# Attends interleaved with transposes, logs of counts moved ahead of the exponents, and the normalisation on ScalarE, in a one-layer language-model tower

## The diff under test

Six things, in one edit. (1) The Ln of the counts, ten of which stood between the exponents of steps 0 to 9, are all done during the score phase. (2) The prologue is reordered: tiles 0 and 1 gather their rows in four quarters, each as soon as its quarter of the scores is stored; the values are placed at step 4, the preparation of Wp and Wf is cut into quarters, the fixing of counts into pairs. (3) In TensorE's main loop a step no longer runs its four transposes first and then its attends; each attend is followed by one transpose. (4) POOL adds the bias in the step of the statistics. (5) `xn` is made by ScalarE (scale and bias) instead of DVE. (6) POOL makes the bias for that, `nmr`.

```diff
-    B_AT = XL_AT + 1
+    B_AT = ST_AT
...
-    COUNTS_EARLY = 6
-    FIX_B, FIX_C = 10, 17
-    WP_AT, TERN_AT = 11, 15
+    FIX_AT = {6: 1, 20: 2, 32: 3, 44: 4, 56: 5, 68: 6, 80: 7}
+    HI_AT, WP_AT, TERN_AT = 7, 9, 16
+    QUAD_TILES = 2
...
# POOL
+            for q in range(QUADS):
+                pool.wait_ge(s_quad[q], 16)
+                for t in range(QUAD_TILES):
+                    fetch_quad(t, q)
...
+                    nc.gpsimd.tensor_scalar(nmr[:, t % 2:t % 2 + 1], mv[:, t % 2, 0:1], rstd[:, t % 2:t % 2 + 1], -1.0,
+                                            ALU.mult, ALU.mult).then_inc(s_rstd, 1)
...
# ACT, score phase
+            for g in range(QUADS):
+                if g + 1 < QUADS:
+                    keep_k(g + 1)
+                keep_scores(g)
+                for e in range(6 + 2 * g, 8 + 2 * g if g + 1 < QUADS else 2 * TPB):
+                    take_log(e)
+                if g + 1 < QUADS:
+                    sum_wf(g)
...
# ACT, main loop
-                if COUNTS_EARLY + n < 2 * TPB:
-                    take_log(COUNTS_EARLY + n)
...
+                if (t := tile_at(n, XN_AT)) is not None:
+                    s = t % 2
+                    act.wait_ge(s_rstd, 2 * t + 2)
+                    wait(act, s_xt, t - 1)
+                    nc.scalar.activation(xn[:, s, :], h2[:, s, :], ACT.Identity, bias=nmr[:, s:s + 1],
+                                         scale=rstd[:, s:s + 1]).then_inc(s_xn, 1)
...
# DVE, main loop
-                if (t := tile_at(n, XN_AT)) is not None:
-                    s = t % 2
-                    dve.wait_ge(s_rstd, t + 1)
-                    wait(dve, s_xt, t - 1)
-                    nc.vector.tensor_scalar(xn[:, s, :], h2[:, s, :], mv[:, s, 0:1], rstd[:, s:s + 1],
-                                            ALU.subtract, ALU.mult).then_inc(s_xn, 1)
...
# PE
+            def transpose(t, u, step):
+                m = t * UNITS + u
+                if step >= len(blocks[u]):
+                    return
+                if step == 0:
+                    pe.wait_ge(s_e, t * UNITS + unit_needs[u] + 1)
+                    wait(pe, s_ring_out, m - NRING + 1)
...
+                k = blocks[u][step]
+                mm = nc.tensor.transpose(ring[m % NRING][:, step * P:step * P + P], rows[:, t % NROW, k * P:k * P + P], ident[:])
+                if step == len(blocks[u]) - 1:
+                    mm.then_inc(s_ring_in, 1)
...
             for n in range(END + 1):
-                if COUNTS_EARLY + n < 2 * TPB:
-                    count(COUNTS_EARLY + n)
-                if unit_at(n, LT) is not None:
-                    transposes(n)
+                if n == LA:
+                    place_values()
+                    for step in range(STEPS):
+                        transpose(0, 1, step)
                 for step in range(STEPS):
                     if (u := unit_at(n, LA)) is not None:
                         attend(*u, step)
+                    if (u := unit_at(n, LT)) is not None and n != LA:
+                        transpose(*u, step)
```

More of the change, by code:

```diff
@@ L76, in lm_tower_kernel @@
     NROW, NRING, NWT = 3, 4, 4
-    COUNTS_EARLY = 6
-    FIX_B, FIX_C = 10, 17
-    WP_AT, TERN_AT = 11, 15
+    FIX_AT = {6: 1, 20: 2, 32: 3, 44: 4, 56: 5, 68: 6, 80: 7}
+    HI_AT, WP_AT, TERN_AT = 7, 9, 16
+    QUAD_TILES = 2
     score_rows = nc.dram_tensor("score_rows", [T, H * T], F32, kind="Internal").ap()
+    quad_rows = [nc.dram_tensor(f"quad_rows{q}", [T, QW], F32, kind="Internal").ap() for q in range(QUADS)]
     ctx = ExitStack()
@@ L146, in lm_tower_kernel @@
         wp_hi, wp_lo, wneg, wtern = (packed[:, i] for i in range(4))
-        wabs = sb("wabs", [P, 1], F32)
-        wsum = sb("wsum", [P, 1], F32)
+        wabs = sb("wabs", [P, KC], F32)
+        wsum = sb("wsum", [P, KC], F32)
+        wall = sb("wall", [P, 1], F32)
         thr = sb("thr", [P, 4], F32)
@@ L152, in lm_tower_kernel @@
         lcount = sb("lcount", [P, B, TPB, T], F32)
-        lfix = sb("lfix", [P, 2, TPB, T], F32)
+        lfix = sb("lfix", [P, 2, 2, T], F32)
         rows = sb("rows", [P, NROW, H * T], F32)
@@ L170, in lm_tower_kernel @@
         rstd = sb("rstd", [P, 2], F32)
+        nmr = sb("nmr", [P, 2], F32)
         ring = [pb(f"ring{i}") for i in range(NRING)]
@@ L186, in lm_tower_kernel @@
         s_s_ps, s_s_act, s_s_dve, s_sdram = sem("s_psum"), sem("s_set_act"), sem("s_set_dve"), sem("s_stored")
+        s_quad = [sem(f"quad_stored{q}") for q in range(QUADS)]
         s_amax, s_gmax, s_kmax, s_up, s_one, s_downs, s_down = (
@@ L193, in lm_tower_kernel @@
         s_rows = [sem(f"rows_in{b}") for b in range(NROW)]
+        s_quad_in = [[sem(f"quad_in{t}_{q}") for q in range(QUADS)] for t in range(QUAD_TILES)]
         s_prow, s_store = [sem("prow_in0"), sem("prow_in1")], [sem("stored0"), sem("stored1")]
@@ L227, in _ @@
             sp.dma_start(bias_b[:], bias.rearrange("(a d) -> a d", a=1).to_broadcast([P, D])).then_inc(s_bias, 16)
-            sp.wait_ge(s_probs, 2)
-            sp.dma_start(probs_dram.rearrange("(c p) n -> p c n", p=TH), probs[:]).then_inc(s_pdram, 16)
             for q in range(QUADS):
@@ L232, in _ @@
                 sp.wait_ge(s_s_dve, 2 * q + 2)
-                sp.dma_start(score_rows[:, QW * q:QW * q + QW].rearrange("(c p) (h t) -> p c h t", p=TH, t=T),
-                             by_id[:, :, HQ * q:HQ * q + HQ, :]).then_inc(s_sdram, 16)
+                sp.dma_start(quad_rows[q].rearrange("(c p) (h t) -> p c h t", p=TH, t=T),
+                             by_id[:, :, HQ * q:HQ * q + HQ, :]).then_inc(s_quad[q], 16)
+            sp.dma_start(score_rows.rearrange("(c p) (h t) -> p c h t", p=TH, t=T), by_id[:]).then_inc(s_sdram, 16)
+            sp.wait_ge(s_probs, 2)
+            sp.dma_start(probs_dram.rearrange("(c p) n -> p c n", p=TH), probs[:]).then_inc(s_pdram, 16)
             for t in range(NT):
@@ L282, in fetch_probs, with fetch_quad @@
                     bass.IndirectOffsetOnAxis(ids_col[:, t:t + 1].bitcast(U32), 0)).then_inc(s_prow[t % 2], 16)
+            def fetch_quad(t, q):
+                nc.gpsimd.indirect_dma_start(
+                    rows[:, t, QW * q:QW * q + QW], None, quad_rows[q][:, :],
+                    bass.IndirectOffsetOnAxis(ids_col[:, t:t + 1].bitcast(U32), 0)).then_inc(s_quad_in[t][q], 16)
             pool.wait_ge(s_idcol, 2)
-            pool.wait_ge(s_sdram, 16 * QUADS)
-            fetch_rows(0)
+            for q in range(QUADS):
+                pool.wait_ge(s_quad[q], 16)
+                for t in range(QUAD_TILES):
+                    fetch_quad(t, q)
             pool.wait_ge(s_amax, 3)
@@ L289, in _ @@
                                            P, ABSMAX).then_inc(s_gmax, 1)
-            for t in range(1, NROW):
+            pool.wait_ge(s_sdram, 16)
+            for t in range(QUAD_TILES, NROW):
                 fetch_rows(t)
@@ L295, in _ @@
                 fetch_probs(t)
-            pool.wait_ge(s_wabs, 1)
+            pool.wait_ge(s_wabs, KC)
             nc.gpsimd.partition_all_reduce(wsum[:], wabs[:], P, RADD).then_inc(s_wsum, 1)
@@ L303, in _ @@
                     fetch_rows(t)
+                if (t := tile_at(n, B_AT)) is not None:
+                    pool.wait_ge(s_h2, t + 1)
+                    wait(pool, s_out, t - 1)
+                    nc.gpsimd.tensor_tensor(h2b[:, t % 2, :], h2[:, t % 2, :], bias_b[:], ALU.add).then_inc(s_h2b, 1)
                 if (t := tile_at(n, ST_AT)) is not None:
@@ L308, in _ @@
                                             ALU.pow).then_inc(s_rstd, 1)
[L309 to L312, removed]
+                    pool.wait_ge(s_rstd, 2 * t + 1)
+                    nc.gpsimd.tensor_scalar(nmr[:, t % 2:t % 2 + 1], mv[:, t % 2, 0:1], rstd[:, t % 2:t % 2 + 1], -1.0,
+                                            ALU.mult, ALU.mult).then_inc(s_rstd, 1)
                     if t + 2 < NT:
@@ L328, in take_log @@
                                      bias=tiny[:, 0:1]).then_inc(s_ln, 1)
-            for e in range(2):
+            for e in range(4):
                 take_log(e)
@@ L333, in _ @@
             nc.scalar.copy(lnt_t[:, 0:2, :], av[0][:, 0:2 * T].rearrange("p (c t) -> p c t", t=T)).then_inc(s_lntt_a, 1)
-            for e in range(2, 4):
+            for e in range(4, 6):
                 take_log(e)
@@ L345, in keep_scores, with sum_wf, keep_v @@
                                    ring[a][0:TH, 0:2 * T].rearrange("p (c t) -> p c t", c=2)).then_inc(s_s_act, 1)
+            def sum_wf(c):
+                act.wait_ge(s_wf, 16)
+                nc.scalar.activation(packed[:, 2:4].bitcast(F32).rearrange("p w c n -> p (w c n)")[:, c * D:c * D + D],
+                                     wf[:, c, :], ACT.Abs, accum_out=wabs[:, c:c + 1]).then_inc(s_wabs, 1)
             keep_k(0)
[L348 to L357, removed]
+            for g in range(QUADS):
[6 more added lines that the diff above has]
+                    sum_wf(g)
+            def keep_v(r):
```

(181 more changed lines are left out.)

## The program it belongs to

```python
h = softmax(table, axis=1)[ids]                      # 4 x 1024 x 512
x = layernorm(h)
q, k, v = x @ Wq.T, x @ Wk.T, x @ Wv.T               # 16 heads of 32
attn = softmax(causal(q @ k.T / sqrt(32)))
h = h + (attn @ v) @ Wp.T
scale = mean(abs(W)); w = clip(round(W / scale), -1, 1) * scale
out = h + layernorm(h) @ w.T + bias
```

## Baseline

| | before |
|---|---|
| median of 3 runs | 496.43 us (492.59 to 497.17) |
| profiled execution | 496.22 us, span 494.5 us |
| TensorE matmul busy | 444.5 us (90%) |
| VectorE (DVE) busy | 403.2 us (82%) |
| ScalarE (ACT) busy | 344.2 us (70%) |
| window 200 to 300 us: PE, DVE, ACT busy | 99.61, 95.23, 75.74 us; granted clock 1.00; 780 matmuls |
| window 50 to 75 us: PE, DVE, ACT busy | 14.17, 8.44, 24.67 us; granted clock 0.50 |
| window 75 to 100 us: PE busy | 15.5 us; granted clock 0.50 |

### Its profile

How to read it: one execution, slowest core, us unless ns; L and a number is a source line. 1 busy time by engine, 2 the same in 40 slices (tenths; PEclk the granted TensorE clock), 3 DMA queues, 4 the chain that set the end, 5 groups by cost and what they waited for, 6 DMA issues and landing times.

```text
span 494.5 us, 10045 instructions
## 1 busy us (share of the span) xinstructions
PE 444.5 (90%) x3223; PEld 368.5 (75%) x3223; DVE 403.2 (82%) x1505; ACT 344.2 (70%) x829; POOL 128.5 (26%) x151
## 2 busy tenths in 40 slices
PE   0979375696999999999999999999999999999984
PEld 0868154586888888888888888888888888888841
DVE  6543412679799999999999999999999999999863
ACT  4223999955777777777777777777777777777710
POOL 3002200003333333333333333333333333332211
PEclk9987555567999999999999999999999999999996
DMA  7543603031344444544444444444444444441111
GB/s 282 221 147 113 266 0 111 1 112 42 135 166 164 161 166 161 176 160 171 169 165 162 156 157 154 155 156 155 154 156 167 165 156 154 156 155 45 48 38 42
DMA packets 15751, 69.47 MB, mean 140 GB/s; under 512 B 1732, under 2 KB 1764, under 8 KB 11604
## 3 DMA queue, kind: packets, MB, share of 16 engines
q0 software_dynamic: 7168, 52.43, 30.7%
q1 hardware_dynamic: 8532, 16.41, 9.2%
HBM read 58.29 MB, written 10.54 MB: 139 GB/s over the span
## 4 chain that ended last, share of the span: by engine, by line
issue 51%; POOL 22%; PE 10%; ACT 9%; DVE 6%; DMA 1%; POOLq 0%; SPq 0%; DVEq 0%; ACTq 0%
POOL wq L312 8%; POOL wq L280 6%; POOL rows L275 6%; PE av L668 4%; POOL rstd L307 3%; ACT L381 3%; ACT L326 2%; ACT rows L381 2%; PE ring L721 2%; PE tl L782 1%; PE av L757 1%; DVE rows L555 1%; ACT lcount L326 1%; DMA tbl<-table 1%; DVE oh L412 1%
## 5 line engine op out<-in xcount | busy, mean ns | idle before, releaser
L757 PEld LDWEIGHTS av<-v_blk,WT 128*128 128x128 f32 x1408 | 209.0, 201 | 26.8 <-ACT WT L371 11.4
L555 DVE CUSTOM_DVE_ANT_0 rows<-rows,lcount,neg_one 128x168 f32<-128x168 f32 x512 | 203.8, 444 | 23.5 <-ACT rows L381 15.7
L757 PE MATMUL av<-v_blk,WT 128*128 128x66 f32 (+1 forms) x1408 | 207.6, 270 | 4.4 <-ACT WT L371 3.2
L381 ACT ACTIVATE rows<-rows,nb 128x168 f32<-128x168 f32 x512 | 188.1, 429 | 25.1 <-DVE nb L555 22.9
L782 PE MATMUL tl<-packed,parts 128*128 128x512 f16 x640 | 187.4, 387 | 1.4 <-DVE parts L620 1.4
L371 ACT COPY WT<-ring 128x512 f32<-128x512 f32 x192 | 101.8, 530 | 66.4 <-PE ring L735 66.2
L735 PE MATMUL ring<-ident,rows 128*128 128x128 f32 x672 | 111.3, 285 | 13.1 <-ACT rows L381 13.1
L735 PEld LDWEIGHTS ring<-ident,rows 128*128 128x128 f32 x672 | 86.4, 150 | 31.1 <-ACT rows L381 17.1
L782 PEld LDWEIGHTS tl<-packed,parts 128*128 128x128 f16 x640 | 71.1, 123 | 29.1 <-issue 2.2
L307 POOL TENSOR_TENSOR rstd<-vs,neg_half 128x1 f32<-128x1 f32 x32 | 18.2, 569 | 203.8 <-DVE vs L607 203.8
L275 POOL DMA_INDIRECT rows<-score_rows,ids_col x32 | 34.1, 1066 | 132.3 <-PE ring L735 104.2
(11 more groups left out here) (102 smaller groups left out, 259.9 us busy)
## 6 DMA issues: line engine op xcount, KB each, us to landing
out<-wv SPq DMA_DIRECT2D x32, 256.0 KB, 2.0
score_rows<-by_id SPq DMA_DIRECT2D x4, 441.0 KB
wk<-wk_t SPq DMA_DIRECT2D x1, 1024.0 KB, 6.2
wq<-wq_t SPq DMA_DIRECT2D x1, 1024.0 KB, 8.6
wv<-wv_t SPq DMA_DIRECT2D x1, 1024.0 KB, 10.7
wp<-wp_t SPq DMA_DIRECT2D x1, 1024.0 KB, 12.9
wf<-wf_t SPq DMA_DIRECT2D x1, 1024.0 KB, 14.7
rows<-score_rows,ids_col POOLq DMA_INDIRECT x32, 6.7
```

Source lines behind the costliest of these rows:

```text
L381: ex = nc.scalar.activation(w, w, ACT.Exp, bias=nb[:, n % 4, a:a + 1], scale=-1.0)
L555: mx = nc.vector.tensor_tensor_reduce(w, w, lcount[:, t // TPB, t % TPB, :], neg_one[:, 0:1], BIG, ALU.add, ALU.min, nb[:, n % 4, a:a + 1])
L757: mm = nc.tensor.matmul(av[b][:, at:at + V1 * (1 + two)], WT[:, m % NWT, step, :], v_blk[:, k // UB, k % UB, :, :].rearrange("p s d -> p ( ...
```

## Timing with the edit

Change in run time: +13.6%.

The changed kernel takes 562.09 us (561.74 to 562.33, 4 runs) against 494.61 us before: a ratio of 1.136 (95% interval 1.129 to 1.143). It is slower by 67.5 us, 2 us above the top of the predicted range.

The account below looks back on a forecast made before the run. The prediction took TensorE to bound the kernel from 130 us on and ScalarE before that. From 496 us it took 20 for the beginning and added about 55 for the steady state: 531 us, range 480 to 560.

Parts of the forecast that it names:

- The gap itself: Between a unit's last transpose and the next step's first attend, waiting for ScalarE's copy: 0.8 + 4 x 0.37 = 2.3 us a tile.
- credit of 0.5 us a tile for the mixing: In TensorE's mixed order, a pair of attends beside a projection hides some 0.04 us, for twelve pairs 0.5 us a tile.
- ScalarE's xn: Where ScalarE makes xn (about 0.5 us) between two casts, its copy comes later still: 0.7 us more.
- The steady state: The tiles after the start lose some 2 us each, over 29 tiles about 55 us.
- The beginning: Ten steps lose about 3.1 us each, 31 us; placing values and half-clock TensorE then bound the start, so 20 us gained.
- VectorE's relief buys nothing: On VectorE (DVE), the relief of 0.62 us a tile was claimed to buy nothing.

## Afterwards

### Why the direction was right and the size too small

**The main cause.** The mixed order of attends and transposes makes the kernel slower. A unit's transposes used to stand at the head of a step; one ScalarE copy then had the step's attends to run under, and the next step's first attend found its data ready. With a transpose behind every attend, the last one is nearly the last matmul of the step. The copy starts only then, and the next attend waits for it. With only the transposes put back at the head of the step the changed kernel took 473.9 instead of 562.1 us, 88 us less; the kernel before with only the mixed order took 564.6 instead of 495.9 us. The prediction named this mechanism, and it held.

**The gap itself** was forecast as 0.8 us in one of six steps and 0.37 us in four others, which projections or turning transposes cover in part, 2.3 us a tile. In the kernel with the mixed order alone the gaps measure 0.84 us (last transpose to next attend 0.95 us, less the transpose's own 0.11 us) and 0.41 us (0.95 us, less 0.11 and two projections of 0.43 us). That is close to the forecast: 0.84 + 4 x 0.41 = 2.5 us a tile.

**The first step that failed: a credit of 0.5 us a tile for the mixing,** by weight loads that hide behind transposes, 0.04 us in each of twelve pairs of attends: 14 us over 29 tiles. Hardly any of it came. In the kernel with the mixed order alone the tile grew by 2.3 us (12.0 to 14.4 us), not by 2.3 - 0.5 = 1.8 us; against gaps of 2.5 us, some 0.2 us at most came back. A pair of attends between transposes does take 0.17 us instead of 0.21 us, but the first pair after each gap takes 0.24 us, because its weight loads wait for the copy too. The step of eight attends and four transposes without cover took 1.24 us (259.23 to 260.47 us) instead of the 1.28 us that they take apart: 0.04 us a step in place of four times 0.04 us. Where the waits for the copy are taken away by attends one step later (xn on VectorE), a gain is seen: by estimate some 11.5 us a tile, without the one wait left, beside 11.7 us with the transposes at the head.

**The second: ScalarE's xn.** It was named with 0.7 us a tile, but the sum of 2.3 - 0.5 + 0.7 = 2.5 us was put down as "some 2 us" and, over 29 tiles, as 55 us instead of 72 us: 17 us lost by rounding. With xn put back on VectorE alone, the changed kernel fell from 562.1 to 543.8 us, from 14.9 to 14.4 us a tile: 0.5 us, somewhat less than its term. The instruction itself takes 0.80 us on ScalarE, not about 0.5 us; on VectorE it took 0.62 us.

**The sum.** The steady state lost 84.6 us (29 tiles of 2.9 us) where 55 us were forecast as 29 tiles of some 2 us. Less the 18.5 us that the beginning gained, that is the 66 us between the two spans. The prediction's own terms, added without rounding, give 496 - 20 + 72 = 548 us instead of 531 us; without the credit they give about 563 us, beside 562 us measured. That they meet so closely is in part luck: the gaps were 0.2 us a tile larger than forecast, xn 0.2 us smaller.

**The beginning** was forecast to gain 20 us; the first output tile was stored 18.5 us earlier, and 23.5 us earlier (106.7 against 130.2 us) with the transposes back at the head, where its first tiles pay nothing for the mixed order. The ten alternations of log and exponent, with two table loads of 1.28 us each, are gone, and behind them stood the placing of the values (10.4 us) and attends at granted clock 0.50, as forecast.

**"VectorE's relief buys nothing"** was right and not enough: moving xn to ScalarE costs time even where the order hides the copy (473.9 us with it, 461.5 us without it, transposes at the head in both). VectorE was busy for about 95 of 100 us before, but TensorE's one wait in the steady state was for ScalarE's copy (0.29 us a tile). ScalarE's xn lies ahead of such a copy: with it TensorE's weight loads waited 0.24 us a tile for the copy (3.9 us, 16 times from 200 to 400 us), without it no wait of TensorE is listed. Over 29 tiles that is 7 of the 12 us; the rest was not taken apart.

**What stays open:** how the 34 us that the rest of the change gains (461.5 against 495.9 us) divide between the beginning, the earlier bias and the new fixing of the counts. In the kernel that has this rest alone, with the transposes at the head and xn on VectorE, the first output stands 25.5 us earlier (104.7 against 130.2 us). Behind it 0.3 us a tile is gained; the traces tie this to TensorE's wait for ScalarE's copy, 0.29 us a tile before and gone there, but no run took these parts one by one.

### What to carry to other kernels

In a ring of transposes, copy and matmul, count what the producer's last instruction of a step leaves as cover for the copy, before counting what a new order hides: an order within a step and the lag between the stages are one decision. A step later for the consumer takes the wait away, but it moves all later stages against the other engines, and here new waits came up in its place: with the attends one step later the changed kernel took 518 us, and 490 us with xn on VectorE too, against 474 and 461 us with the transposes at the head. Write the sum out to its last term: here every term was on paper, and the rounding and an unproved credit took the time out of the range.

### What the runs showed of the hardware

VectorE can be held for the whole of a GpSimd instruction. In the kernel before, the addition of the log counts (two inputs in SBUF) took 1.47 us instead of 0.38 us when it started together with GpSimd's addition of the bias (starts 0.01 us apart), once a tile. Timelines of DVE and of POOL, before:

```profile
261.70 1.47 DVE L555 CUSTOM_DVE_ANT_0 rows<-rows,lcount,neg_one 128x168 f32<-128x168 f32 x1
```
```profile
261.71 1.26 POOL L312 TENSOR_TENSOR wq<-wv,bias_b 128x512 f32<-128x512 f32 x1
```

How long it is held goes by what is left of GpSimd's instruction. In the kernel with the mixed order alone GpSimd's addition (1.26 us) started 0.56 us ahead of VectorE's, which took 0.90 us; in the changed kernel with the attends one step later GpSimd's (1.34 us) started 0.14 us ahead, and VectorE's took 1.40 us. In all three kernels VectorE's ended 0.20 us after GpSimd's.

The bias in the step of the statistics takes the hold away only where GpSimd does not come first, as it still does with the later attends. In the kernel with the transposes at the head and xn on VectorE, GpSimd's addition started while such an addition ran and went on beside the statistics, which read one input and were not held. Timelines of DVE and of POOL there:

```profile
254.61 0.38 DVE L581 CUSTOM_DVE_ANT_0 rows<-rows,lcount,neg_one 128x168 f32<-128x168 f32 x1
254.92 0.69 DVE L633 BATCH_NORM_STATS2 st<-wv 128x6 f32<-128x512 f32 x1
```
```profile
254.78 1.34 POOL L322 TENSOR_TENSOR wq<-wv,bias_b 128x512 f32<-128x512 f32 x1 [3.98 <-DVE wv L627]
```

The Trainium skill, page "SBUF — State Buffer", section "SBUF: two separate sides", says that a VectorE operation with two SBUF inputs and a GpSimd operation that reads SBUF share one pair of ports as an exclusive lock, and the later one is blocked until the other ends. The traces agree: 1.47, 1.40 and 0.90 us with the hold, 0.38 us where VectorE's addition was first, and 0.69 us for the one-input statistics beside GpSimd. In the kernel before the two starts are too close to tell which came first.

TensorE's clock fell from its full level of 2.4 GHz in the kernel with the later attends and ScalarE's xn, where TensorE stood still for about 1.1 us in one place of each tile: 0.72 granted in 5.5 us, with projections that follow each other by 0.42 instead of 0.22 us at the lower level of 1.2 GHz. It fell in one tile of four. In the changed kernel, whose gaps are shorter and more in number, the clock stayed at 1.00 from 200 to 400 us; so it did with the later attends and xn on VectorE, where TensorE stood still for 1.0 us in each tile. What sets the fall off is not shown.
